# Graph network, four sum layers: one-hots built by ScalarE, and a wait on GpSimd's queue after every second group

## The chip, the cores and the metric

The kernel is one program on one core of a Trainium2 chip. The metric is the device time of one execution in microseconds (us). The kernel before takes 4943.15 us, the median of three runs (4942.18 to 4951.16).

## What is computed

A graph of N = 3125 nodes with 256 features and E = 53125 directed edges, sorted by destination, passes through seven edge layers: one attention layer with 8 heads and edge features, three layers that average over the incoming edges (each followed by two matrix products), one layer that sums over the incoming edges with degree norms, and two attention layers with 4 heads. After four of the stages stands a residual with a layer norm. Cut to what matters for the change, each of the four middle layers needs a segment sum:

```
msg = x[src]                                       # one row of 256 floats for each edge
agg = jax.ops.segment_sum(msg, dst, num_segments=n)
mean = agg / jnp.maximum(deg, 1.0)[:, None]        # layers 1 to 3; layer 4 sums, with norms outside
```

## The kernel before

All is float32. The edges are padded to 53248 and cut into 416 tiles of 128 edges; 8 tiles make a group (T = 8), 52 groups a layer (NG = 52). The padding edges stand at the end of the last group, and `lay_out` gives them source node 0. LAYERS lists the layers: number 0 is "gat_edge" (8 heads), numbers 1 to 4 are "sum", numbers 5 and 6 are "gat" (4 heads). Between layers runs a node stage (`node_pe`, `node_act`, `node_dve`), which makes the table of the next layer; the table is written to DRAM, and the next layer's gathers wait for that.

The engines run queues of their own, written out by hand and tied by counting semaphores. In a sum layer, for group g:

- GpSimd (its part of the program, L1827) issues 8 indirect DMAs, each a gather of 128 rows of 1 KB, `rows<-table,src_idx`. There are four buffers of rows; ahead of a group's gathers it waits until the group four before has freed its buffer (`rows_free`). `rests(kind, g, k)` says after which gather GpSimd waits until that gather and all before it in the buffer have landed: in the gat_edge layer after each fourth (k % 4 == 3), in the others never. `wait_alone` is a wait followed by a semaphore increment of its own.
- VectorE, in `sum_dve`, goes step by step: `hot_group(g + 1)`, then `add_group(g)`. `hot_group` makes the eight 128x128 one-hot tiles of the next group by one comparison of `iota` with `local` (the edge's node less the group's first node), one instruction of 128x1024 (L1359); in layer 1 it also copies the inverse degrees (L1358). `add_group` adds the group's sums to the accumulator `acc` (L1323), then counts up `windows_done` and `rows_free`.
- TensorE, in `sum_pe`, waits for the rows, for windows_done of the group two before and for the one-hots (`tile_ready`), multiplies one-hots by rows (L633, 8 products in float32, 16 records), waits for ScalarE's copy and transposes the sums (L640).
- ScalarE, in `sum_act`, copies the sums out of PSUM (L1043, in layer 1 after L1041).

The one-hots have two buffers, `sum_hot`, in the tile `attr`. A group whose edges span more than 128 nodes runs a further window, in which VectorE makes its own one-hots. The 4-head layers make theirs on ScalarE (`hot` in `gat_act`): eight activations Abs(local - iota) (L994), then one Relu(1 - x) over the eight (L998).

Of the kernel before, what the change touches and what calls it, by code (L numbers as in the profile page):

```python
# [28 lines left out]
ALU = mybir.AluOpType  # L29
ACT = mybir.ActivationFunctionType  # L30
# [3 lines left out]
P = 128  # L34
# [15 lines left out]
T = 8  # L50
NG = TILES // T
# [31 lines left out]
def is_last(g):  # L83
    return isinstance(g, int) and g == NG - 1


def gnn_program(nc, a, out, stop):
    last_stage = NL - 1 if stop is None else stop
    ctx = ExitStack()
    with ctx:  # L90
        def sb(name, shape, dt=F32):
            return ctx.enter_context(nc.sbuf_tensor(name, shape, dt))

        def sem(name):
            return ctx.enter_context(nc.semaphore(name))
# [16 lines left out]
        bias = sb("bias", [P, 7, FC])  # L112
# [3 lines left out]
        iota = sb("iota", [P, T * P])  # L116
# [4 lines left out]
        unit = sb("unit", [P, 1])  # L121
# [10 lines left out]
        local = sb("local", [P, TILES])  # L132
# [34 lines left out]
        sum_hot = attr_all[:, :].rearrange("p (b t n) -> p b t n", b=2, t=T)  # L167
# [92 lines left out]
        tile_ready = sem("tile_ready")  # L260
        sum_ready = sem("sum_ready")
        added = sem("added")
        onehot_ready = sem("onehot_ready")
        windows_done = sem("windows_done")
# [5 lines left out]
        more_nodes = sem("more_nodes")  # L270
        more_copied = sem("more_copied")
        hot_step = sem("hot_step")
        rescaled = sem("rescaled")
        al_ready = sem("al_ready")
        alT_ready = sem("alT_ready")
# [82 lines left out]
        def sum_loop(eng, step):  # L358

            for j in range(SUM_BUFS):  # L360
                step(j, 0, j)
            with eng.Fori(1, NG // SUM_BUFS - 1) as i:
                for j in range(SUM_BUFS):
                    step(SUM_BUFS * i + j, i, j)
            for j in range(SUM_BUFS):
                step(NG - SUM_BUFS + j, NG // SUM_BUFS - 1, j)
# [61 lines left out]
        def src_rows(l, par):  # L428
            kind, _, W = LAYERS[l]
            at = par * T * (W if kind == "sum" else TW)  # L430
            return rows[:, at:at + T * W].rearrange("p (t w) -> p t w", t=T)
# [5 lines left out]
        def rests(kind, g, k):  # L437

            if kind == "gat_edge":
                return k % 4 == 3  # L440
            return False

        def gat_loop(eng, step, chain=None, per=0):
# [177 lines left out]
        def sum_pe(pe, l, turns, sum_turns):  # L621
            mm = nc.tensor.matmul
            pe.wait_ge(row_out, ROWS * (l + 1))
            mean = l in MEAN_LAYERS

            def turned_inverse(into, row):

                mm(into, row, one[:, :], start=True, stop=True)

            def node_sums_of(par):  # L630

                for k in range(T):
                    ins = mm(node_ps[par % 2], sum_hot[:, par % 2, k, :], src_rows(l, par)[:, k, 0:D],  # L633
                             start=k == 0, stop=k == T - 1)
                return ins

            def turned(par):

                for f in range(FC):
                    ins = nc.tensor.transpose(sum_ps[par % 2][f], node_sums[:, par % 2, f * P:(f + 1) * P], ident[:, :])  # L640
                return ins

            def sum_group(g, h, par):
                rows_landed(pe, l, par, h)
                pe.wait_ge(windows_done, NG * l + g - 1)
                pe.wait_ge(tile_ready, NG * (l - 1) + g + 1)
                if l == MEAN_LAYERS[0]:
                    pe.wait_ge(inverse_ready, g + 1)
                    turned_inverse(ps[:, 0, par:par + 1], inverse_row[par % 2])
                node_sums_of(par).then_inc(node_ready, 1)  # L650
                pe.wait_ge(node_copied, NG * l + g + 1)
                turned(par).then_inc(sum_ready, 1)

                def window(w):
                    pe.wait_ge(more_ready, turns.now() + 1)
                    if mean:
                        turned_inverse(ps[:, 1, 0:1], inverse_row[2])
                    node_sums_of(par).then_inc(more_nodes, 1)
                    pe.wait_ge(more_copied, sum_turns.now() + 1)
                    turned(par).then_inc(more_summed, 1)  # L660
                    turns.next()
                    sum_turns.next()
                further_windows(pe, g, window)

            sum_loop(pe, sum_group)
# [368 lines left out]

        def sum_act(act, l):

            def step(g, h, par):
                act.wait_ge(windows_done, NG * l + g - 1)
                wait_alone(act, node_ready, NG * l + g + 1)
                if l == MEAN_LAYERS[0]:  # L1040
                    nc.scalar.activation(mean_of[:, bass.ds(g, 1)], ps[:, 0, par:par + 1], ACT.Copy).then_inc(mean_held, 1)  # L1041
                    wait_alone(act, mean_held, g + 1)
                nc.scalar.activation(node_sums[:, par % 2, :], node_ps[par % 2], ACT.Copy,  # L1043
                                     scale=mean_of[:, bass.ds(g, 1)] if l in MEAN_LAYERS else 1.0).then_inc(node_copied, 1)

            sum_loop(act, step)

        def node_act(act, s):
# [263 lines left out]
        def sum_dve(dve, l, turns, sum_turns):  # L1312
            V = nc.vector
            node_reg = dve.alloc_register(f"node{l}")

            def make_onehot(g, k, w, par):

                return V.tensor_scalar(sum_hot[:, par % 2, k, :], iota[:, 0:P] if w is None else iota[:, bass.ds(w * P, P)],
                                       local[:, bass.ds(g * T + k, 1)], None, ALU.is_equal)

            def add_window(node, par):
                win = acc[:, :, bass.ds(node, P)]
                return V.tensor_tensor(win, win, sums_ps[par % 2], ALU.add)  # L1323

            def add_group(g, par):

                node = V.value_load(base[0:1, bass.ds(g, 1)], min_val=0, max_val=N)
                dve.wait_ge(added, NG * l + g + 1)
                dve.wait_ge(sum_ready, NG * l + g + 1)
                add_window(node, par).then_inc(added, 1)  # L1330

                def window(w):
                    start = V.value_load(base[0:1, bass.ds(g, 1)], min_val=0, max_val=N)
                    dve.reg_mov(node_reg, start + w * P)
                    if l in MEAN_LAYERS:
                        V.tensor_copy(inverse_row[2], inv_row[:, bass.ds(V.snap(node_reg, min_val=0, max_val=N), P)])
                    for k in range(T):
                        ins = make_onehot(g, k, w, par)
                    ins.then_inc(more_ready, 1)
                    dve.wait_ge(more_nodes, sum_turns.now() + 1)  # L1340
                    if l in MEAN_LAYERS:
                        ins = V.tensor_scalar(node_sums[:, par % 2, :], node_ps[par % 2], ps[:, 1, 0:1], None, ALU.mult)
                    else:
                        ins = V.tensor_copy(node_sums[:, par % 2, :], node_ps[par % 2])
                    ins.then_inc(more_copied, 1)
                    sum_turns.next()
                    dve.wait_ge(more_summed, turns.now() + 1)
                    add_window(V.snap(node_reg, min_val=0, max_val=N), par).then_inc(more_added, 1)
                    dve.wait_ge(more_added, turns.now() + 1)
                    turns.next()  # L1350
                further_windows(dve, g, window)
                dve.sem_inc(windows_done, 1)
                dve.sem_inc(rows_free, 1)

            def hot_group(g, par):
                if l == MEAN_LAYERS[0]:
                    node = V.value_load(base[0:1, bass.ds(g, 1)], min_val=0, max_val=N)
                    V.tensor_copy(inverse_row[par % 2], inv_row[:, bass.ds(node, P)]).then_inc(inverse_ready, 1)  # L1358
                V.tensor_tensor(sum_hot[:, par % 2, :, :], iota[:, 0:P].unsqueeze(1).broadcast_to([P, T, P]),  # L1359
                                local[:, bass.ds(g * T, T)].unsqueeze(2).broadcast_to([P, T, P]), ALU.is_equal).then_inc(tile_ready, 1)  # L1360

            def step(g, h, par):
                if not is_last(g):
                    hot_group(g + 1, par + 1)
                add_group(g, par)

            if l in MEAN_LAYERS:
                for b in range(2):
                    dve.wait_ge(deg_held[b], 16 * ((NCH + 1 - b) // 2))
            hot_group(0, 0)  # L1370
            sum_loop(dve, step)

        def gat_dve(dve, l, ch, turns, sum_turns):
# [657 lines left out]
```

## Time and profile before

| | us |
|---|---|
| median of three runs | 4943.15 |
| the profiled execution | 4947.41 |
| its span, first to last instruction | 4945.6 |
| TensorE busy | 3484.1 |
| VectorE busy | 2010.9 |
| ScalarE busy | 1161.3 |
| GpSimd busy | 2930.7 |

All rows come from that one profiled execution, whose time outside the span is 1.8 us. PE is a TensorE matmul, PEld its weight load, DVE VectorE, ACT ScalarE, POOL GpSimd, SP SyncE; a q behind a name is the engine's sequencer. "issue" is time in which the engine waited for nothing that the profile shows. PEclk is the granted TensorE clock as a share of full speed. A busy engine need not be the bound, and idle time of an engine that isn't the bound costs nothing.

### The profile page before, as it was taken

Reading aid. Unit: us, or ns where it says so; the run is one execution under the profiler, and the core shown is the slowest. Engines: PE = TensorE matmul, PEld = TensorE weight load, DVE = VectorE, ACT = ScalarE, POOL = GpSimd, SP = SyncE. Lnnn points to the kernel's source line nnn. Section 1 sums busy time; section 2 is a strip of 40 time slices with the busy share of each in tenths; the row PEclk is TensorE's granted clock in tenths of the full one; section 3 lists DMA queues with packets and bytes.
Section 4 is the critical chain, followed back from the end, with each engine's and each line's share of the span. In section 5 each row is a group of like instructions: output and inputs, shape, how many; then the busy total and the mean of one; then the engine's idle time right before and its main releaser. Section 6 shows DMA issues by size and latency. Waiting matters only on the chain.

```text
span 4945.6 us, 60862 instructions
## 1 busy us (share of the span) xinstructions
PE 3484.1 (70%) x14500; PEld 2402.4 (49%) x14501; DVE 2010.9 (41%) x4393; ACT 1161.3 (23%) x3026; POOL 2930.7 (59%) x3013
## 2 busy tenths in 40 slices
PE   4888888875666755656556685666758887588885
PEld 3555555544544544444444454444445554355553
DVE  3777777641111111111111151111346666566666
ACT  1444434310000100001000010000154443444442
POOL 1444555407777377774777716777357774477760
PEclk6888888877777877778877777666778787688876
DMA  6555555403333233332333313333235553355540
GB/s 189 158 157 157 159 159 158 123 23 98 99 101 100 79 101 100 102 102 80 100 99 101 100 40 102 102 103 103 61 108 139 137 138 94 89 139 138 139 118 27
DMA packets 280484, 546.82 MB, mean 111 GB/s; under 512 B 72515, under 2 KB 161655, under 8 KB 280223
## 3 DMA queue, kind: packets, MB, share of 16 engines
q0 software_dynamic: 140416, 391.24, 28.8%
q1 hardware_dynamic: 139807, 152.86, 10.6%
q14 instruction: 190, 1.56, 0.1%
q8 instruction: 71, 1.16, 0.1%
HBM read 512.47 MB, written 31.37 MB: 110 GB/s over the span
## 4 chain that ended last, share of the span: by engine, by line
POOL 43%; issue 18%; PE 17%; DMA 9%; DVE 9%; ACT 1%; DVEq 1%; SPq 1%; POOLq 0%; ACTq 0%
POOL rows L1827 43%; DMA rows<-table,src_idx 9%; PE ps L717 6%; PE ps L878 3%; PE ps L858 2%; PE ps L828 2%; DVE rows L1431 2%; PE ps L681 1%; PE ps L820 1%; DVE inv L1537 1%; ACT norm L1026 1%; DVE attr L1386 1%; DVEq L1436 1%; DVE ps L1420 1%; DVE segmax L1420 1%
## 5 line engine op out<-in xcount | busy, mean ns | idle before, releaser
L1827 POOL DMA_INDIRECT rows<-table,src_idx x2912 | 2891.8, 993 | 1702.9 <-issue 843.1
L633 PE MATMUL ps<-rows,attr 128*128 128x256 f32 x3328 | 1215.5, 544 | 572.9 <-DMA rows<-table,src_idx 518.1
L633 PEld LDWEIGHTS ps<-rows,attr 128*128 128x128 f32 x3328 | 929.0, 286 | 814.3 <-issue 327.8
L1323 DVE TENSOR_TENSOR acc<-acc,ps 128x256 f32 x208 | 87.7, 422 | 1649.7 <-PE ps L640 1649.7
L1359 DVE TENSOR_TENSOR attr<-iota,local 128x1024 f32<-128x1024 f32 x208 | 254.8, 1226 | 205.3 <-issue 136.3
L717 PE MATMUL ps<-rows,attr 128*128 128x260 f32 x832 | 311.1, 524 | 37.9 <-DVE rows L1431 37.9
L1043 ACT ACTIVATE rows<-ps,mean_of 128x256 f32<-128x256 f32 x156 | 73.8, 473 | 1065.4 <-PE ps L633 1058.7
L717 PE MATMUL ps<-rows,w_roots 128*128 128x260 f32 x832 | 296.3, 504 | 28.9 <-DVE rows L1431 28.1
L505 PE MATMUL ps<-rT,attr 128*128 128x272 f32 x832 | 293.3, 484 | 8.2 <-DVE norm L1149 5.8
L540 PE MATMUL ps<-rows,rT 128*128 128x272 f32 x832 | 279.9, 492 | 12.1 <-DVE rows L1203 12.1
L1431 DVE TENSOR_TENSOR rows<-rows,ps 128x1024 f32<-128x1024 f32 x208 | 249.2, 1198 | 2.6 <-ACT rows L1006 1.4
L717 PEld LDWEIGHTS ps<-rows,attr 128*128 128x128 f32 x832 | 199.0, 257 | 91.6 <-DVE rows L1431 40.4
L717 PEld LDWEIGHTS ps<-rows,w_roots 128*128 128x128 f32 x832 | 191.7, 247 | 80.4 <-DVE rows L1431 30.3
L540 PEld LDWEIGHTS ps<-rows,rT 128*128 128x128 f32 x832 | 186.6, 236 | 65.1 <-DVE rows L1203 13.8
L505 PEld LDWEIGHTS ps<-rT,attr 128*128 128x128 f32 x832 | 176.3, 229 | 67.2 <-issue 29.5
L640 PE MATMUL ps<-ident,rows 128*128 128x128 f32 x416 | 91.1, 301 | 156.4 <-ACT rows L1043 156.4
L1149 DVE TENSOR_TENSOR norm<-rT,ps 128x528 f32<-128x528 f32 x208 | 143.6, 691 | 129.5 <-PE ps L505 125.5
L933 ACT ACTIVATE rT<-ps 128x512 f32<-128x512 f32 x208 | 124.2, 597 | 290.2 <-PE ps L492 288.9
L994 ACT ACTIVATE w_roots<-iota,local 128x128 f32<-128x128 f32 x416 | 127.2, 388 | 177.9 <-DVEq L1474 177.9
L994 ACT ACTIVATE attr<-iota,local 128x128 f32<-128x128 f32 x416 | 127.2, 387 | 157.8 <-DVEq L1474 157.8
L640 PEld LDWEIGHTS ps<-ident,rows 128*128 128x128 f32 x416 | 41.8, 141 | 239.8 <-ACT rows L1043 239.8
L1155 DVE TENSOR_REDUCE al<-norm 128x16 f32<-128x528 f32 x208 | 143.6, 690 | 1.9
(226 smaller groups left out, 3948.9 us busy)
## 6 DMA issues: line engine op xcount, KB each, us to landing
rT<-table SPq DMA_DIRECT2D x416, 136.0 KB, 2.6
rows<-table,src_idx POOLq DMA_INDIRECT x2912
high_rows<-in_tiles SPq DMA_DIRECT2D x156, 256.0 KB, 3.4
table<-rows SPq DMA_DIRECT2D x24, 512.0 KB, 2.9
table<-rows SPq DMA_DIRECT2D x12, 528.0 KB, 3.0
pens<-pen_rows SPq DMA_DIRECT2D x52, 96.2 KB
pens<-pen_rows SPq DMA_DIRECT2D x104, 48.1 KB
attr_parts<-acc SPq DMA_DIRECT2D x9, 416.0 KB
```

The source lines that it names most:

```text
L505: ins = mm(ps[:, i, 0:TW], edge_turned[:, par, k, :], spans[:, k, :], start=True, stop=True)
L540: ins = mm(edge_node_ps[par], edge_hot[par][:, k, :], src_rows(l, b)[:, k, 0:TW], start=k == 0, stop=k == T - 1)
L633: ins = mm(node_ps[par % 2], sum_hot[:, par % 2, k, :], src_rows(l, par)[:, k, 0:D], start=k == 0, stop=k == T - 1)
L640: ins = nc.tensor.transpose(sum_ps[par % 2][f], node_sums[:, par % 2, f * P:(f + 1) * P], ident[:, :])
L717: ins = mm(gat_node_ps[par], gat_hot[par][:, k, :], src_rows(l, b)[:, k, 0:D + H], start=k == 0, stop=k == T - 1)
L878: ins = mm(into, x[:, f, k * P:(k + 1) * P], w_table[s + 1][:, f, 0:w], start=f == 0, stop=f == 1)
L994: ins = nc.scalar.activation(gat_hot[par][:, k, :], iota[:, 0:P], ACT.Abs, scale=-1.0, bias=local[:, bass.ds(g * T + k, 1)])
L1149: V.tensor_tensor(prod[:, q % 2, :, :], enc[:, q % 2, :, :], h_ps[:, :, H:TW], ALU.mult).then_inc(prod_ready, 1)
L1155: V.tensor_reduce(grid(al)[:, 2 * q:2 * q + 2, :], prod[:, q % 2, :, :].rearrange("p t (h d) -> p t h d", h=H), AX.X, ALU.add).then_inc(re ...
L1359: V.tensor_tensor(sum_hot[:, par % 2, :, :], iota[:, 0:P].unsqueeze(1).broadcast_to([P, T, P]), local[:, bass.ds(g * T, T)].unsqueeze(2).b ...
L1431: V.tensor_tensor(x[:, :, 0:D].rearrange("p t (h d) -> p t h d", h=H), x[:, :, 0:D].rearrange("p t (h d) -> p t h d", h=H), gat_ex_ps[b % ...
L1827: pool.indirect_dma_start(src_rows(l, par)[:, k, :], None, tables[l][:, :], bass.IndirectOffsetOnAxis(ap=src_idx[:, g * T + k:g * T + k + ...
```

## The change

In the sum layers the one-hots are no longer made by VectorE. `sum_act` gets a `hot(g, par)` of the form that the 4-head layers have, run for group 0 ahead of the loop and for group g + 1 ahead of the copy of group g; it takes over the wait on windows_done. `hot_group` becomes `inverse_group` and keeps the copies of layer 1. TensorE gets one more wait, on `added`, for the group two before. `rests` is true in sum layers after the last gather (k = 7) of every odd group, so that GpSimd waits there until the eight tiles of rows of that group have landed. The further windows, the node stages and the other layers stay as they are.

```diff
--- before.py
+++ after.py
@@ -270,6 +270,7 @@
         more_nodes = sem("more_nodes")
         more_copied = sem("more_copied")
         hot_step = sem("hot_step")
+        sum_hot_step = sem("sum_hot_step")
         rescaled = sem("rescaled")
         al_ready = sem("al_ready")
         alT_ready = sem("alT_ready")
@@ -438,6 +439,8 @@
 
             if kind == "gat_edge":
                 return k % 4 == 3
+            if kind == "sum":
+                return k == T - 1 and g % 2 == 1
             return False
 
         def gat_loop(eng, step, chain=None, per=0):
@@ -643,6 +646,7 @@
             def sum_group(g, h, par):
                 rows_landed(pe, l, par, h)
                 pe.wait_ge(windows_done, NG * l + g - 1)
+                pe.wait_ge(added, NG * l + g)
                 pe.wait_ge(tile_ready, NG * (l - 1) + g + 1)
                 if l == MEAN_LAYERS[0]:
                     pe.wait_ge(inverse_ready, g + 1)
@@ -1034,8 +1038,19 @@
 
         def sum_act(act, l):
 
+            def hot(g, par):
+                act.wait_ge(windows_done, NG * l + g - 1)
+                for k in range(T):
+                    ins = nc.scalar.activation(sum_hot[:, par % 2, k, :], iota[:, 0:P], ACT.Abs, scale=-1.0,
+                                               bias=local[:, bass.ds(g * T + k, 1)])
+                ins.then_inc(sum_hot_step, 1)
+                act.wait_ge(sum_hot_step, NG * (l - 1) + g + 1)
+                nc.scalar.activation(sum_hot[:, par % 2, :, :], sum_hot[:, par % 2, :, :], ACT.Relu, scale=-1.0,
+                                     bias=unit[:, :]).then_inc(tile_ready, 1)
+
             def step(g, h, par):
-                act.wait_ge(windows_done, NG * l + g - 1)
+                if not is_last(g):
+                    hot(g + 1, par + 1)
                 wait_alone(act, node_ready, NG * l + g + 1)
                 if l == MEAN_LAYERS[0]:
                     nc.scalar.activation(mean_of[:, bass.ds(g, 1)], ps[:, 0, par:par + 1], ACT.Copy).then_inc(mean_held, 1)
@@ -1043,6 +1058,7 @@
                 nc.scalar.activation(node_sums[:, par % 2, :], node_ps[par % 2], ACT.Copy,
                                      scale=mean_of[:, bass.ds(g, 1)] if l in MEAN_LAYERS else 1.0).then_inc(node_copied, 1)
 
+            hot(0, 0)
             sum_loop(act, step)
 
         def node_act(act, s):
@@ -1352,22 +1368,20 @@
                 dve.sem_inc(windows_done, 1)
                 dve.sem_inc(rows_free, 1)
 
-            def hot_group(g, par):
+            def inverse_group(g, par):
                 if l == MEAN_LAYERS[0]:
                     node = V.value_load(base[0:1, bass.ds(g, 1)], min_val=0, max_val=N)
                     V.tensor_copy(inverse_row[par % 2], inv_row[:, bass.ds(node, P)]).then_inc(inverse_ready, 1)
-                V.tensor_tensor(sum_hot[:, par % 2, :, :], iota[:, 0:P].unsqueeze(1).broadcast_to([P, T, P]),
-                                local[:, bass.ds(g * T, T)].unsqueeze(2).broadcast_to([P, T, P]), ALU.is_equal).then_inc(tile_ready, 1)
 
             def step(g, h, par):
                 if not is_last(g):
-                    hot_group(g + 1, par + 1)
+                    inverse_group(g + 1, par + 1)
                 add_group(g, par)
 
             if l in MEAN_LAYERS:
                 for b in range(2):
                     dve.wait_ge(deg_held[b], 16 * ((NCH + 1 - b) // 2))
-            hot_group(0, 0)
+            inverse_group(0, 0)
             sum_loop(dve, step)
 
         def gat_dve(dve, l, ch, turns, sum_turns):
```

## Rows read from the trace of the kernel before

**Rows 1.** Page, part 4 (chain that ended last) and part 5 (costliest groups).

```profile
POOL 43%; issue 18%; PE 17%; DMA 9%; DVE 9%; ACT 1%; DVEq 1%; SPq 1%; POOLq 0%; ACTq 0%
...
L1827 POOL DMA_INDIRECT rows<-table,src_idx x2912 | 2891.8, 993 | 1702.9 <-issue 843.1
...
L1359 DVE TENSOR_TENSOR attr<-iota,local 128x1024 f32<-128x1024 f32 x208 | 254.8, 1226 | 205.3 <-issue 136.3
```

**Rows 2.** Sum layers: length, busy PE, PEld, DVE, ACT, POOL (instructions), clock, DMA share, GB/s.

```profile
1120.40:1665.70 545.30, 341.89 (x1020) 259.74 (x1020) 89.50 (x151) 32.87 (x102) 418.78 (x416) 0.74 0.35 100
1725.60:2264.60 539.00, 309.57 (x918) 230.32 (x918) 82.98 (x101) 24.14 (x51) 412.57 (x416) 0.74 0.35 101
2323.30:2866.90 543.60, 316.54 (x918) 235.34 (x918) 82.84 (x101) 24.14 (x51) 417.19 (x416) 0.76 0.35 100
2983.00:3515.20 532.20, 335.35 (x918) 249.00 (x918) 83.04 (x101) 19.54 (x51) 405.71 (x416) 0.69 0.36 104
```

**Rows 3.** Line L1827, the whole kernel: durations in ns, min/median/max.

```profile
L1827 POOL DMA_INDIRECT rows<-table,src_idx x2912: 940/946/1999, 90.0 to 4801.9; - x195
```

**Rows 4.** Waits of GpSimd in layer 2: in total, times, longest.

```profile
POOL rows L1827 <- issue: 126.4, 415, 0.3
POOL rows L1827 <- DMA table<-rows: 60.0, 1, 60.0
```

**Rows 5.** Timeline in layer 2, groups 44 to 46: start, length, instruction, idle before.

```profile
2192.63 1.23 DVE L1359 TENSOR_TENSOR attr<-iota,local 128x1024 f32<-128x1024 f32 x1 [1.20 <-issue]
2193.04 1.63 POOL L1827 DMA_INDIRECT rows<-table,src_idx  x1 [0.30 <-issue]
...
2194.97 0.95 POOL L1827 DMA_INDIRECT rows<-table,src_idx  x1 [0.30 <-issue]
...
2201.18 0.42 DVE L1323 TENSOR_TENSOR acc<-acc,ps 128x256 f32 x1 [7.33 <-PE ps L640]
2201.22 0.95 POOL L1827 DMA_INDIRECT rows<-table,src_idx  x1 [0.30 <-issue]
...
2202.51 1.23 DVE L1359 TENSOR_TENSOR attr<-iota,local 128x1024 f32<-128x1024 f32 x1 [0.90 <-issue]
2203.73 0.95 POOL L1827 DMA_INDIRECT rows<-table,src_idx  x1 [0.30 <-issue]
...
2204.17 6.07 PE L633 MATMUL ps<-rows,attr 128*128 128x256 f32 x16 [3.19 <-DMA rows<-table,src_idx]
...
2210.44 0.47 ACT L1043 ACTIVATE rows<-ps,mean_of 128x256 f32<-128x256 f32 x1 [9.95 <-PE ps L633]
```

**Rows 6.** ScalarE and GpSimd in a 4-head layer, timeline.

```profile
4008.53 2.44 ACT L994 ACTIVATE attr<-iota,local 128x128 f32<-128x128 f32 x8 [3.12 <-DVEq L1474]
...
4009.16 0.94 POOL L1827 DMA_INDIRECT rows<-table,src_idx  x1 [0.30 <-issue]
...
4010.41 0.95 POOL L1827 DMA_INDIRECT rows<-table,src_idx  x1 [0.30 <-issue]
4011.01 1.15 ACT L998 ACTIVATE attr<-attr,unit 128x1024 f32<-128x1024 f32 x1
...
4011.66 0.95 POOL L1827 DMA_INDIRECT rows<-table,src_idx  x1 [0.30 <-issue]
```

**Rows 7.** Chain in order of time, end of the gat_edge layer: start, length, what.

```profile
957.59 0.08 issue
...
957.68 0.76 issue
...
962.88 2.77 DMA rows<-table,src_idx
...
970.20 3.66 DMA rows<-table,src_idx
```

**Rows 8.** Waits of GpSimd in the whole gat_edge layer.

```profile
POOL rows L1827 <- DMA rows<-table,src_idx: 335.1, 101, 4.6
```

**Rows 9.** Chain around the last gather of layer 2.

```profile
2263.64 3.84 DMA rows<-table,src_idx
```

## The prediction

> **What bounds the kernel now.** I read the page first. GpSimd holds 43% of the chain that ended last, under one line, L1827, the gathers; VectorE's one-hots, L1359, are 208 instructions of 1226 ns and not in that chain [rows 1]. So the question is what GpSimd does in the four sum layers, and I went on to the windows of these layers, first gather to last: 545.3, 539.0, 543.6 and 532.2 us [rows 2]. In each GpSimd works 406 to 419 us on 416 gathers. What it waits for stands in the table of its waits: in layer 2 nothing but the table at the start and 415 times 0.3 us of its own issue [rows 4]. No buffer and no engine ever holds it. The pace of a layer is therefore the pace of one queue: a gather has a median of 946 ns [rows 3], and 0.30 us until the next one makes 1.25 us; 416 of them make 520 us. What a layer has above 520 us is in the gathers themselves: the longest is 1999 ns [rows 3].
>
> The timeline shows where that comes from. At 2192.63 VectorE starts L1359, 1.23 us long; the gather that starts at 2193.04, inside it, takes 1.63 us where its neighbours take 0.95. The L1359 at 2202.51 also meets gathers, and the one at 2203.73 shows that not each meeting costs [rows 5]. The sum of the surplus is had from the windows: 418.78 + 412.57 + 417.19 + 405.71 = 1654.25 us busy, less 4 x 416 x 0.946 = 1574.1, is 80 us [rows 2, 3]. The other VectorE instruction of a group, L1323 at 2201.18, overlaps the gather at 2201.22, which stays at 0.95 [rows 5].
>
> TensorE is not the bound: in the group shown it starts at 2204.17, 2.0 us after the last gather of its group ended (2201.22 + 0.95 = 2202.17), and its products end 6.07 us later; then ScalarE copies [rows 5]. With transposes and add that is under 9 us of a period of over 10. Its clock of 0.69 to 0.76 in these layers [rows 2] is thus hidden, except in the last group of a layer.
>
> **The change, part by part.**
>
> *Removed: L1359 from VectorE.* The 80 us of surplus go, in so far as L1359 causes them all. In layer 1 the copies L1358 stay; they are far shorter. I take 80 and bound it by 70 and 84 (84 when 0.30 us of issue also shrinks a little). If each of the 208 instructions held GpSimd for its whole 1.23 us [rows 1], the removal would be worth 256 us; the rows have 80 us of lengthening in all, 0.39 us for each instruction, so I don't use that sum (rival E). The Trainium skill (SBUF — State Buffer, "SBUF: two separate sides") has such a rule: VectorE with two SBUF inputs and a GpSimd operation that reads SBUF exclude each other, and "the other fully blocks".
>
> *Added: one-hots on ScalarE.* Eight Abs take 2.44 us and the Relu 1.15 us in a 4-head layer [rows 6], 3.6 us a group. ScalarE is busy for 20 to 33 us of a sum layer [rows 2], so there is room. It stands ahead of the copy of group g on the same queue, and TensorE waits for that copy. It can start when the add of group g - 1 is done, about when L1359 started: 2202.51. It would end at 2206.1; the copy is wanted at 2210.24 when the products end [rows 5], so 4.1 us are left. Even if the products ran in half the time, the copy would be wanted at 2207.2 and 1.1 us are left. Cost 0. Without that cover it would shift TensorE by at most a few us in a group, and TensorE has over 1 us in each and four row buffers ahead of GpSimd. Does it lengthen gathers as L1359 did? In the 4-head layer the gathers at 4009.16, 4010.41 and 4011.66 run under Abs and Relu and take 0.94, 0.95 and 0.95 [rows 6]. Cost 0.
>
> *Moved and added waits.* The wait on windows_done moves with the one-hots and asks for the group before instead of two before; that is the add at 2201.18, long done. TensorE's wait on added asks for the add of the group two before, done some 10 us earlier. Cost 0 both.
>
> *Added: the rest of GpSimd after each odd group.* This is on the path that sets the end. Behind the wait on the same queue stand the eight gathers of the next group, and behind these TensorE. Nothing of a rest can be made up later, since GpSimd never has slack: it issues back to back. There are 26 rests a layer; the one after group 51 has no gather behind it (the next waits for the table of the next layer anyway), so 25 x 4 = 100 count. The price of one: the gat_edge layer has such rests. At its end, with little other DMA traffic, a gather lands 2.77 us after its start, 1.82 us after the end of its record [rows 7]. Then GpSimd needs 0.08 us for the second wait (the one for a free buffer, which here always follows, as k = 7) and 0.76 us before the gather starts [rows 7], with 0.06 us of sequencer between: 0.90 us. The gap is 2.73 us in place of 0.30, so a rest costs 2.43 us, and 100 cost 243 us.
>
> The bounds: at the low side, the rows of a group in the sum layers let TensorE start 2.0 us after the last gather [rows 5]; these rows could have landed a little before 1.82, and I take a gap of 2.55, which makes 225 us. At the high side stand all 101 rests of the gat_edge layer, 335.1 us, a mean of 3.32 [rows 8]; half of them have no second wait, so 3.4 us, which makes 310 us. These run beside the loads that SP issues in that layer; the sum layers have none (a DMA share of 0.35, all of it gathers) [rows 2], so I stay with the undisturbed one. Higher still is the last gather of layer 2, 3.84 us from start to landing [rows 9], and that of gat_edge with 3.66 [rows 7]. With 2.89 us after the record and 0.90 a rest would cost 3.49 and all of them 349 us. But the last gather of a layer is the one in which 123 of the 128 edges are padding and read row 0, so I hold it for slow by its addresses. If it is the empty queue that makes it slow, this is the price; it is a rival below.
>
> The Trainium skill (DMA: Bandwidth & Descriptors, "Anatomy of one DMA — SWDGE (gpsimd) path") gives about 2.0 us + bytes / 436e3 for such a DMA. For 128 KB that is an estimate of 2.3 us; counted from the end of the record, the rests would cost 100 x (2.3 + 0.9 - 0.3) = 290 us, and the kernel would take some 5153. The row shows 1.82 for it, and the row decides.
>
> **The sum.** -80 + 243 = +163 us. On the profiled execution: 4947.41 + 163 = 5110. The median of the runs is 4.3 us lower, so 4943.15 + 163 = **5106 us**. In the same way 225 - 84 = +141 gives 5084, and 310 - 70 = +240 gives 5183.
>
> **The rivals.**
>
> *A. The rests cost what they cost on average in the gat_edge layer, or what the last gather shows.* For it: 101 rests there against my two rows, and 3.66 and 3.84 us for gathers with nothing behind them [rows 7 to 9]. Against it: TensorE's start 2.0 us after the last gather in the middle of a layer [rows 5], and no SP traffic. Time: 4943 + 230 = 5173, at most 4943 + 349 - 80 = 5212. Chance 0.22. A landing between the two lies inside the range.
>
> *B. Faster: the rests are absorbed.* The mechanism: 1.25 us is then not the time that GpSimd needs to write the descriptors of a gather but the pace at which a full queue takes them; after a rest the queue is empty, the next gathers come faster and make up for the wait. It decides from the point where a rest costs less than 0.8 us net (80 us over 100 rests). If all of it is absorbed, only the 80 us count: 4863. For it: gathers run back to back at one constant pace. Against it: the gathers behind the rests of the gat_edge layer are included in the same median of 946 ns [rows 3], and the DMA engines are busy for a third of the time [rows 2]. Chance 0.05.
>
> *C. The change does not do what it says: the lengthening stays.* ScalarE's one-hots, or L1323 and L1358, would then lengthen the gathers as much: 4943 + 243 = 5186. Against it the gathers of 0.94 and 0.95 in rows 6. Chance 0.04.
>
> *D. The late one-hot.* ScalarE's 3.6 us fall behind the products after all, and TensorE's chain of some 8.9 us becomes 12.5 us, 25.0 for two groups against GpSimd's 20 + 2.7 = 22.7 us. That is 26 x 4 x 2.3 = 240 us above the forecast: 5346. It needs the add of group g - 1 to be over 4 us later than in rows 5. Chance 0.02.
>
> *E. Faster: L1359 holds GpSimd in full.* The mechanism is that of the first part, 208 x 1.23 = 256 us given back against 243 us of rests: 4930. Against it: 416 gathers at 1.25 us already fill 520 us of each layer, so there is no place where another 176 us could be lost today. Chance 0.01.
>
> **How the numbers follow.** The forecast, 5084 to 5140 around 5106, has 0.65, A 0.22, B 0.05, C 0.04, D 0.02, E 0.01, and 0.01 that gain and rests cancel. B and E are faster, the cancelling is no change, all others are slower. For 8 in 10 I go from 5075 to 5185, which holds the forecast, the average of gat_edge and nearly C, and leaves out the dearest rest and B. A difference of under 0.2%, 10 us, can't be told from no change. Faster by more: 0.06; within: 0.01; slower: 0.93.
>
> **What the changed profile would show.** The gathers in the sum layers all at 0.95 (busy 394 us a layer in place of 406 to 419): the first step is right. GpSimd's waits with about 25 in each layer for rows<-table: their mean is the price; 2.7 us is right, 3.4 is rival A, under 1.1 is B. Sum layers of some 580 us, 520 + 25 x 2.43, each. Pitches between gathers of under 1.25 us after a rest would show B. ScalarE's copy starting later than the end of the products would show D. The prediction is wrong if the landing in an empty queue is not what the one undisturbed rest shows, or if VectorE's remaining instructions take over the lengthening.

## The result

The changed kernel takes 5147.49 us (median of 8 runs, 5128.79 to 5154.45) against 4942.67 us (8 runs): 204.8 us more, a ratio of 1.0409 (95% interval 1.0392 to 1.0425). Its profiled execution took 5152.09 us with a span of 5150.0 us, 204.4 us more than the span before.

The page of the changed kernel, busy times and chain (the gathers are now L1841, the one-hots on ScalarE L1044 and L1048):

```profile
PE 3465.3 (67%) x14500; PEld 2388.2 (46%) x14501; DVE 1764.3 (34%) x4185; ACT 1909.6 (37%) x4898; POOL 2852.6 (55%) x3013
...
POOL 38%; issue 20%; PE 16%; DMA 15%; DVE 8%; ACT 1%; DVEq 1%; SPq 1%; POOLq 0%; ACTq 0%
...
L1841 POOL DMA_INDIRECT rows<-table,src_idx x2912 | 2813.7, 966 | 1989.1 <-issue 843.9
...
L1044 ACT ACTIVATE attr<-iota,local 128x128 f32<-128x128 f32 x1664 | 508.3, 388 | 360.3 <-DVEq L1368 360.3
...
L1048 ACT ACTIVATE attr<-attr,unit 128x1024 f32<-128x1024 f32 x208 | 238.6, 1147 | 6.7
```

Against [rows 1] GpSimd's share of the chain fell from 43% to 38%, and a gather takes 966 ns on average instead of 993: the gathers are shorter. The DMA's share of the chain rose from 9% to 15%: the waits for landings are now on it.

The four sum layers from first to last gather (columns as in [rows 2]: length, busy PE, PEld, DVE, ACT, POOL, clock, DMA share, GB/s):

```profile
1129.50:1715.30 585.80, 332.97 (x1020) 253.58 (x1020) 32.34 (x100) 215.74 (x561) 393.26 (x416) 0.73 0.32 93
1775.50:2362.90 587.40, 315.79 (x918) 234.76 (x918) 21.49 (x51) 207.08 (x510) 393.16 (x416) 0.73 0.32 93
2424.20:3015.20 591.00, 314.39 (x918) 233.90 (x918) 21.22 (x51) 207.20 (x510) 393.14 (x416) 0.73 0.32 92
3135.20:3722.40 587.20, 313.20 (x918) 232.86 (x918) 21.50 (x51) 202.44 (x510) 393.16 (x416) 0.73 0.33 94
```

GpSimd is busy for 393 us in each, which is 416 gathers of 945 ns on average; none is longer than 0.97 us. Yet the layers are longer than in [rows 2], by 40.5, 48.4, 47.4 and 55.0 us, 191 us together. GpSimd's waits in layer 2 (in total, times, longest) say where this is:

```profile
POOL rows L1841 <- issue: 125.0, 390, 1.9
POOL rows L1841 <- DMA rows<-table,src_idx: 69.1, 25, 4.3
```

25 rests take 69.1 us, 2.76 us each on average and 4.3 at the longest, where [rows 4] has none. And the longest "issue" gap is 1.9 us where it was 0.3. The timeline shows one of these, behind a rest (start, length, instruction, idle before it):

```profile
1840.61 0.95 POOL L1841 DMA_INDIRECT rows<-table,src_idx  x1 [0.30 <-issue]
1844.26 0.94 POOL L1841 DMA_INDIRECT rows<-table,src_idx  x1 [2.70 <-DMA rows<-table,src_idx]
1847.06 0.94 POOL L1841 DMA_INDIRECT rows<-table,src_idx  x1 [1.86 <-issue]
1848.31 0.95 POOL L1841 DMA_INDIRECT rows<-table,src_idx  x1 [0.30 <-issue]
```

The gather at 1844.26 starts 2.70 us after the one before ended; then, with nothing to wait for, the next one comes after 1.86 us instead of 0.30. In the four layers there are 17 such short gaps, each just behind the first gather after a rest, and one every 96 gathers.

The sum of the trace: the surplus of the gathers (what each takes above 946 ns, added up) falls from 81.8 us, put at 82.6 in the expectations below, to 0.5; 100 rests with a mean gap of 2.765 us instead of 0.30 cost 246.5 us; 17 short gaps of 1.86 instead of 0.30 cost 26.5 us. -81.3 + 246.5 + 26.5 = 191.7 us against the 191 measured in the layers. The other 13 us of this pair of executions lie outside them: 9 us up to the first gather of layer 1 and 7 in the three node stages between the sum layers, less 3 behind the last of them. The other traces don't repeat the 9 us: layer 1 starts at 1120.4 us in the kernel before, at 1129.6 here and at 1119.7 to 1124.9 in the executions below.

### The profile page after: what moved, and what is told of

It is laid out like the page before. It is cut to its first block, busy times and chain, and to the rows that moved or that the text cites. A ratio compares the mean times of both kernels' runs of the same rounds, so it can differ in the third digit from the quotient of the medians.

```text
span 5150.0 us, 64016 instructions
## 1 busy us (share of the span) xinstructions
PE 3465.3 (67%) x14500; PEld 2388.2 (46%) x14501; DVE 1764.3 (34%) x4185; ACT 1909.6 (37%) x4898; POOL 2852.6 (55%) x3013
## 3 DMA queue, kind: packets, MB, share of 16 engines
q14 instruction: 194, 1.59, 0.1%
## 4 chain that ended last, share of the span: by engine, by line
POOL 38%; issue 20%; PE 16%; DMA 15%; DVE 8%; ACT 1%; DVEq 1%; SPq 1%; POOLq 0%; ACTq 0%
POOL rows L1841 38%; DMA rows<-table,src_idx 14%; PE ps L721 5%; PE ps L882 2%; PE ps L862 2%; PE ps L832 2%; DVE rows L1445 1%; PE ps L685 1%; PE ps L824 1%; DVE inv L1551 1%; PE ps L636 1%; ACT norm L1030 1%; DVE attr L1400 1%; PE ps L843 1%; DVE ps L1434 0%
## 5 line engine op out<-in xcount | busy, mean ns | idle before, releaser
L1841 POOL DMA_INDIRECT rows<-table,src_idx x2912 | 2813.7, 966 | 1989.1 <-issue 843.9
L636 PE MATMUL ps<-rows,attr 128*128 128x256 f32 x3328 | 1190.6, 535 | 739.2 <-DMA rows<-table,src_idx 714.2
L636 PEld LDWEIGHTS ps<-rows,attr 128*128 128x128 f32 x3328 | 911.3, 281 | 973.4 <-issue 578.0
L1044 ACT ACTIVATE attr<-iota,local 128x128 f32<-128x128 f32 x1664 | 508.3, 388 | 360.3 <-DVEq L1368 360.3
L1048 ACT ACTIVATE attr<-attr,unit 128x1024 f32<-128x1024 f32 x208 | 238.6, 1147 | 6.7
L721 PEld LDWEIGHTS ps<-rows,attr 128*128 128x128 f32 x832 | 194.2, 251 | 89.3 <-DVE rows L1445 38.6
L998 ACT ACTIVATE attr<-iota,local 128x128 f32<-128x128 f32 x416 | 127.1, 388 | 158.0 <-DVEq L1488 158.0
```

The lines of the kernel that those rows point to most:

```text
L721: ins = mm(gat_node_ps[par], gat_hot[par][:, k, :], src_rows(l, b)[:, k, 0:D + H], start=k == 0, stop=k == T - 1)
L998: ins = nc.scalar.activation(gat_hot[par][:, k, :], iota[:, 0:P], ACT.Abs, scale=-1.0, bias=local[:, bass.ds(g * T + k, 1)])
L1044: ins = nc.scalar.activation(sum_hot[:, par % 2, k, :], iota[:, 0:P], ACT.Abs, scale=-1.0, bias=local[:, bass.ds(g * T + k, 1)])
L1048: nc.scalar.activation(sum_hot[:, par % 2, :, :], sum_hot[:, par % 2, :, :], ACT.Relu, scale=-1.0, bias=unit[:, :]).then_inc(tile_ready, 1)
L1841: pool.indirect_dma_start(src_rows(l, par)[:, k, :], None, tables[l][:, :], bass.IndirectOffsetOnAxis(ap=src_idx[:, g * T + k:g * T + k + ...
```

## Experiments

All times are medians of two to five executions, with the ratio to the kernel before run beside them and its 95% interval.

### The two halves by themselves

**One-hots on ScalarE alone.** The changed kernel less this edit:

```diff
-            if kind == "sum":
-                return k == T - 1 and g % 2 == 1
```

> The one-hots on ScalarE alone; GpSimd never rests in a sum layer. Theory (two separate terms: the lengthening of the gathers goes, the rests are added): the sum layers of the kernel before have 82.6 us of gathers longer than 946 ns, and none is left, so 4942.7 - 82 = 4861 us. No gap over 0.5 us between gathers in the sum layers. Rival (the rests are there because back-to-back gathers without VectorE's brake congest their queue): gathers or landings grow, TensorE starts later than 2 us after the last gather, and the time is 4900 us or more.

Measured: 4870.45 us, ratio 0.9841 (0.9819 to 0.9863). The sum layers, same columns:

```profile
1119.70:1640.60 520.90, 338.84 (x1020) 257.59 (x1020) 32.62 (x100) 215.77 (x561) 394.22 (x416) 0.74 0.37 105
1700.80:2221.70 520.90, 308.15 (x918) 229.43 (x918) 21.53 (x51) 207.01 (x510) 394.27 (x416) 0.77 0.37 105
2281.00:2801.80 520.80, 314.86 (x918) 233.89 (x918) 21.52 (x51) 207.18 (x510) 394.16 (x416) 0.76 0.37 105
2917.30:3438.20 520.90, 312.62 (x918) 232.63 (x918) 21.51 (x51) 202.48 (x510) 394.17 (x416) 0.76 0.37 106
```

All four are 520.8 or 520.9 us long: 416 gathers at 1.25 us and nothing else. There is no gap over 0.5 us in them. The layers give back 77 us against [rows 2], and 1.59% of 4945 us is 79. The rests were not needed to keep the queue from congestion. ScalarE's 3.6 us a group, 202 to 216 us busy a layer, cost nothing.

**Rests alone.** The kernel before plus this edit:

```diff
+            if kind == "sum":
+                return k == T - 1 and g % 2 == 1
```

> The kernel before with the rests alone; VectorE makes the one-hots. Theory of plain addition: 100 rests of 2.76 us in place of 0.30 us (246 us) and the short gaps of 1.86 us seen in the changed kernel (17 x 1.56 = 27 us), so 4942.7 + 273 = 5216 us. Rival (the two parts overlap: VectorE's comparison of 1.23 us falls into GpSimd's gap in every second group, where it lengthens nothing): the lengthening is about halved to 40 us and the time is about 5175 us.

Measured: 5196.43 us, ratio 1.0505 (1.0483 to 1.0526), 250 us more. The trace has 100 rests of 2.73 us, 17 short gaps, 14 of them of 1.85 or 1.86 us and three of 0.9, and 69.8 us of lengthened gathers where there were 81.8: 243 + 23.6 - 12 = 254.6 us. So the parts overlap, but by 12 us and not by half; the median lies between the two expectations, some 20 us from each. Its layers 1 and 3:

```profile
1124.90:1734.40 609.50, 328.04 (x1020) 250.53 (x1020) 89.19 (x150) 32.91 (x102) 419.27 (x416) 0.73 0.31 90
...
2457.00:3060.50 603.50, 311.10 (x918) 231.52 (x918) 82.77 (x101) 24.18 (x51) 408.15 (x416) 0.74 0.32 90
```

GpSimd is busy for 419 and 408 us here, 393 in the changed kernel: the lengthening is VectorE's, whatever the rests do. One of the comparisons did fall into a gap, as the rival had it, and the next one did not:

```profile
1862.24 1.23 DVE L1361 TENSOR_TENSOR attr<-iota,local 128x1024 f32<-128x1024 f32 x1 [1.16 <-issue]
...
1863.56 0.94 POOL L1829 DMA_INDIRECT rows<-table,src_idx  x1 [2.70 <-DMA rows<-table,src_idx]
...
1872.02 1.23 DVE L1361 TENSOR_TENSOR attr<-iota,local 128x1024 f32<-128x1024 f32 x1 [0.82 <-issue]
1872.61 1.46 POOL L1829 DMA_INDIRECT rows<-table,src_idx  x1 [0.30 <-issue]
1874.37 0.94 POOL L1829 DMA_INDIRECT rows<-table,src_idx  x1 [0.30 <-issue]
```

The first L1361 (the comparison) lies in the gap before 1863.56; the second meets the gather at 1872.61, which takes 1.46 us. The comparisons in which a gather starts fall from 200 to 123 of 208, but each of these costs more, 0.55 us on average instead of 0.41, so little is saved.

The two halves do not quite add up to the whole: -1.59% and +5.05% make 3.46%, and the changed kernel has 4.09%, which is 31 us more. The overlap of 12 us and the three shorter gaps, 3 us, explain about half of it; the other 16 us are no more than the intervals of the three ratios allow.

### What a rest costs

**Waiting for rows that have long landed.** The same instructions on GpSimd's queue, another thing waited for:

```diff
                         if rests(kind, g, k):
-                            wait_alone(pool, src_landed[par], LANDED_BEFORE[l][par] + g // ROW_BUFS[l] * 16 * T + 16 * (k + 1))
+                            q = g if kind == "gat_edge" else g - 1
+                            wait_alone(pool, src_landed[q % ROW_BUFS[l]],
+                                       LANDED_BEFORE[l][q % ROW_BUFS[l]] + q // ROW_BUFS[l] * 16 * T + 16 * (k + 1))
```

> As the changed kernel, with the same instructions on GpSimd's queue, but after an odd group GpSimd waits for the rows of the group before, issued 10 us earlier, and not for those of the same group. Theory (a rest costs the landing and the start after it, not the instructions): no gap over 0.5 us, 4861 us as without rests. Rival (a semaphore wait of any kind stops the queue for 0.8 us): 100 x 0.8 = 80 us more, 4941 us.

Measured: 4866.87 us, ratio 0.9839 (0.9817 to 0.9861), the same as with no rests. Its waits in layer 2:

```profile
POOL rows L1841 <- issue: 126.4, 415, 0.3
```

415 issues, the longest 0.3 us. A wait whose semaphore has already reached its value costs nothing here; what costs is to empty the queue: the landing of the last gather and the start after it. The chain of the changed kernel around the rest shown above (start, length, what) takes it apart:

```profile
1840.61 2.78 DMA rows<-table,src_idx
...
1843.43 0.08 issue
...
1843.53 0.73 issue
...
1845.20 1.86 issue
```

Start to landing 2.78 us, of which 0.95 us are the gather's own record; then 0.08 us for the second wait and 0.73 us until the next gather starts.

**More and fewer rests.** After every fourth group, and after every group:

```diff
-                return k == T - 1 and g % 2 == 1
+                return k == T - 1 and g % 4 == 3
```

> As the changed kernel with the rests after every fourth group (g % 4 = 3): 12 a layer with gathers behind them. Theory (each rest has its own price, and the short gaps come wherever a rest stands just ahead of each 96th gather, which is so here too): 4868 us without rests, plus 48 x 2.45 = 118, plus 17 x 1.56 = 27, is 5013 us. Rival (the price depends on how much is in flight before a rest, so fewer rests cost more each): 3 us or more for each, over 5040 us.

```diff
-                return k == T - 1 and g % 2 == 1
+                return k == T - 1
```

> As the changed kernel with a rest after every group: 51 a layer with gathers behind them. Theory (the price of a rest is fixed): 4868 + 204 x 2.45 + 27 = 5395 us, 250 us above the changed kernel. Rival (part of a rest is hidden once TensorE or ScalarE wait as well): under 5350 us.

Measured: 4983.23 us, ratio 1.0079 (1.0057 to 1.0101), and 5382.34 us, ratio 1.0886 (1.0862 to 1.0910). Against 0.9841 without rests these are 2.38% and 10.45% of 4946 us, 118 and 517 us. 48 rests with a mean of 2.75 us give 48 x 2.45 = 118 us; 204 of 2.69 us and 17 short gaps give 488 + 27 = 515 us. The waits of GpSimd in layer 2, with a rest after every fourth group and after every group:

```profile
POOL rows L1841 <- DMA rows<-table,src_idx: 32.8, 12, 3.4
```

```profile
POOL rows L1841 <- DMA rows<-table,src_idx: 133.6, 50, 2.7
```

(The 51st rest of the second is booked under "issue".) The price of a rest is the same within 3% for 12, 25 or 51 a layer; both rivals fall. My own number for every fourth group was 30 us too high: I had counted 17 short gaps, and this trace has none. Every 96th gather lies 16 gathers away from any rest there, which I had worked out wrongly; the miss speaks for the explanation that follows.

### The short gaps

**Rests after even groups.**

```diff
-                return k == T - 1 and g % 2 == 1
+                return k == T - 1 and g % 2 == 0 and g > 0
```

> As the changed kernel, but the rests stand after the even groups 2 to 50 instead of the odd ones: again 25 in a layer with gathers behind them. The short gaps of 1.86 us come every 96 gathers, each time just behind the first gather after a rest. Theory (they are seen only because a rest stands right before that place): with the rests 8 gathers earlier or later they are gone, 17 x 1.56 = 27 us less: about 5120 us. Rival (they belong to the place in the queue and to rests as such): they stay, 5147 us.

Measured: 5116.56 us, ratio 1.0342 (1.0320 to 1.0363). The layers:

```profile
1123.00:1703.90 580.90, 334.98 (x1020) 255.26 (x1020) 32.68 (x101) 215.80 (x561) 393.97 (x416) 0.74 0.33 94
1766.30:2348.30 582.00, 315.42 (x918) 234.83 (x918) 21.52 (x51) 206.75 (x509) 393.99 (x416) 0.74 0.33 94
2407.10:2989.60 582.50, 315.05 (x918) 234.50 (x918) 21.52 (x51) 207.08 (x510) 394.05 (x416) 0.74 0.33 94
3104.80:3687.40 582.60, 317.98 (x918) 236.43 (x918) 21.51 (x51) 202.41 (x510) 394.00 (x416) 0.73 0.33 95
```

They have 25 rests each with means of 2.72 to 2.79 us, as before, and no short gap. 4 x 520.8 + 246 = 2329 us, and the four lengths make 2328. Moving the same number of rests by eight gathers is worth 0.67% or 33 us by the ratios, 23 us by the layers. So something that comes once in 96 gathers is hidden while the queue holds work and shows as 1.56 us when a rest has just emptied it. With a rest after every group the 17 gaps are there again, at the same places in the queue; without rests the 17 gathers at these places start 0.30 us after the one before, like all others. What it is that comes every 96 gathers no run shows; the same period stands in the gat_edge layer of the kernel before, with four such gaps, of which the last lies 96 gathers ahead of the first in layer 1, although that layer has four times as many rests for 96 gathers, which speaks for a count of gathers rather than of instructions. That remains an argument.

### What lengthens the gathers, and the last gather

**Eight comparisons with one tensor input, on VectorE.** The kernel before with:

```diff
-                V.tensor_tensor(sum_hot[:, par % 2, :, :], iota[:, 0:P].unsqueeze(1).broadcast_to([P, T, P]),
-                                local[:, bass.ds(g * T, T)].unsqueeze(2).broadcast_to([P, T, P]), ALU.is_equal).then_inc(tile_ready, 1)
+                for k in range(T):
+                    ins = make_onehot(g, k, None, par)
+                ins.then_inc(tile_ready, 1)
```

> The kernel before, its one comparison of two tensors (1.23 us, 128x1024) replaced on VectorE by eight comparisons of iota with one value for each partition (128x128), as its further windows use. Theory (what lengthens the gathers is the second tensor read from SBUF for 1.23 us): the lengthening of 82 us is gone, about 4862 us. Rival (any VectorE work of this kind from SBUF to SBUF blocks them): eight short instructions lengthen the gathers by about as much, 0.3 to 0.4 us a group, 4925 to 4945 us.

Measured: 4871.27 us, ratio 0.9850 (0.9830 to 0.9870), as fast as with ScalarE's one-hots. One group of it:

```profile
1814.32 0.94 POOL L1828 DMA_INDIRECT rows<-table,src_idx  x1 [0.30 <-issue]
1815.26 1.66 DVE L1318 TENSOR_SCALAR attr<-iota,local 128x128 f32<-128x128 f32 x8 [0.82 <-issue]
1815.57 0.99 POOL L1828 DMA_INDIRECT rows<-table,src_idx  x1 [0.30 <-issue]
...
1816.87 0.95 POOL L1828 DMA_INDIRECT rows<-table,src_idx  x1 [0.30 <-issue]
...
1823.77 1.66 DVE L1318 TENSOR_SCALAR attr<-iota,local 128x128 f32<-128x128 f32 x8 [0.88 <-issue]
1824.37 0.95 POOL L1828 DMA_INDIRECT rows<-table,src_idx  x1 [0.30 <-issue]
```

The eight comparisons keep VectorE for 1.66 us, longer than the one of 1.23 us in [rows 5], and the gathers under them take 0.99 and 0.95 us. In all four layers the lengthening is 9.6 us instead of 81.8. So it isn't VectorE at work, nor its bytes, and it could be taken from VectorE's queue by a change of form, without ScalarE. The remedy isn't perfect: two gathers of layer 1, each with a copy of L1358 and the eight comparisons behind it on VectorE meanwhile, took 2.43 and 2.23 us.

What the long comparison does to a gather stands in the trace of the kernel before. In its sum layers no gather that was under way when L1359 began is longer than 0.98 us. Of the gathers that start inside L1359, at least 0.06 us after its start and over 0.2 us ahead of its end, there are 151, and every one of them ends 0.81 to 0.84 us after the end of L1359, however early it started. In [rows 5] the comparison of 2192.63 ends at 2193.86, and the gather of 2193.04 at 2194.67; in the run with the rests alone, above, the two ends are 1873.25 and 1874.07. A gather is held until the comparison is over, and pays what is left of it, less 0.13 us. That is at most 1.05 us and, over the 208 comparisons, 0.39 us on average.

The run with eight comparisons changes two things at once, the second tensor input and the length of one instruction. The 4-head layers of the kernel before have instructions that differ in one of them:

```profile
3674.57 1.18 DVE L1431 TENSOR_TENSOR rows<-rows,ps 128x1024 f32<-128x1024 f32 x1
3674.74 0.94 POOL L1827 DMA_INDIRECT rows<-table,src_idx  x1 [0.30 <-issue]
...
3699.96 0.46 DVE L1386 TENSOR_SCALAR attr<-high_rows,rank 128x1024 bf16<-128x1024 bf16 x1
3700.03 1.22 POOL L1827 DMA_INDIRECT rows<-table,src_idx  x1 [0.30 <-issue]
```

L1431 is as long as L1359 and has two tensor inputs, but one of them lies in PSUM (`ps`); 191 of the 208 have a gather start inside them, and none is lengthened by more than 0.02 us. So length alone does nothing here. L1386 has one tensor input, in SBUF and in bf16, and holds a gather in the same way: the one at 3700.03 ends 0.83 us after it, and so, within 0.01 us, do all 13 that meet it alone and start in its first 0.25 us. So a second tensor input isn't needed either. In these rows the form of the instruction and where its inputs lie go with whether it holds a gather, and its length with how long. Why eight short ones of 128x128 in float32 hold so little, whether by their form or because a gather slips in between two of them, no run shows.

**Padding edges that read spread rows.** One-hots on ScalarE alone, with:

```diff
-    src_p = np.concatenate([src, np.zeros(PAD_E - E, src.dtype)])
+    src_p = np.concatenate([src, np.arange(PAD_E - E, dtype=src.dtype) * 25])
```

> As the one-hots on ScalarE alone, with the source nodes of the 123 padding edges set to nodes 0, 25, 50 ... instead of node 0 for all; these edges have no part in the output. Theory (the last gather of a layer lands 2.9 us after its end and not 1.8 because it reads one row 123 times): the last landing comes down by 1 us in each of up to seven layers, 4868 - 5 = 4863 us, within what can be told; in the trace 2.9 us from start to landing instead of 3.8. Rival (it is late because nothing is queued behind it): 3.8 us as before, 4868 us.

Measured: 4865.38 us, ratio 0.9837 (0.9820 to 0.9853); the time can't be told from 0.9841. The trace can. The last gather of layer 4 without and with it, in the chain (start, length to landing):

```profile
3437.12 3.82 DMA rows<-table,src_idx
```

```profile
3437.61 2.73 DMA rows<-table,src_idx
```

In the four sum layers it took 3.50, 3.84, 3.53 and 3.82 us to land, and takes 2.77, 3.32, 2.75 and 2.73. The queue is as empty behind it in both, so it was the one row read 123 times, 0.8 us a layer on average (0.5 to 1.1). This is the lowest median of the study, 1.6% below the kernel before and 5.5% below the changed one, and the only step of it that the time shows is the one-hots.

## Why the prediction was right, and where it was short

The forecast was 5106 us in a range of 5075 to 5185; the median is 5147. The direction and the two mechanisms held; what fell short is the sum, which lacked a term. The median lies inside the range but 7 us above the narrower one, 5084 to 5140, that the prediction gave 0.65.

- **The bound.** Right. GpSimd's queue sets the pace of the sum layers; where no gather is lengthened, a layer is 416 gathers at 1.25 us plus the gaps, to within 1 us.
- **L1359 removed, 80 us.** Right: the surplus was 81.8 us, 81.3 of it went, and the half by itself is worth 1.6%, 79 us. Rival E's 256 us would need each comparison to cost its whole length. It costs only what is left of it when a gather starts, so E fell. The Trainium skill (SBUF — State Buffer, "SBUF: two separate sides") says that of a VectorE instruction with two SBUF inputs and a GpSimd one that reads SBUF, the later "fully blocks". The trace agrees for a gather that starts second: 151 of 151 wait for the end of L1359. The other way round it shows nothing of the kind: the 151 comparisons that begin while a gather is under way take 1.20 to 1.25 us like the rest. Of the prediction's rows, the gather at 2203.73 touches the comparison by only 0.01 us and proves little. A better one is the gather that started at 2202.48, 0.03 us ahead of the comparison, and took 0.95.
- **One-hots on ScalarE, 0 us.** Right: no lengthened gather under them, and no wait behind them. Rivals C and D fell.
- **The moved and added waits, 0 us.** Right; a wait on something long done costs nothing on GpSimd either.
- **The price of a rest, 2.43 us.** Nearly right: 2.465 us, 246.5 us for the 100 that count. The one undisturbed rest at the end of the gat_edge layer was the right row to take. The average of that layer, rival A, would have given 310 us, and the last gather of a layer 349 us; the latter was slow by its addresses, as the run with spread rows showed, not by the empty queue behind it. The prediction's other estimate, 5153 us, lies nearer to the median only by luck: it takes 2.3 us from the end of the record to the landing, where the chain of the changed kernel has 1.83, and lacks the short gaps.
- **What was missing.** The 17 short gaps, 26.5 us. "Nothing of a rest can be made up later" was right, but a rest also exposes something that a full queue hides. The kernel before had four of these gaps in its gat_edge layer, of 1.2 to 1.5 us, behind rests; its timeline would have shown them, and I read only the rests themselves there. 5106 + 26.5 + 3.5 - 1.3 for the terms above is 5135; 12 to 13 us are left to the median, about what the pair of traces has outside the sum layers. The interval of the ratio alone is 8 us to each side; whether these 13 us are chance or belong to the change stays open.
- **Rival B** fell for good: the gathers behind a rest come at 1.25 us like all others, but for the 17 short gaps, which are longer.

## What to carry to other kernels

Where one queue issues back to back, each wait for its own last transfer costs the whole time to landing plus the restart, and costs it in full; count these waits first, and ask what a full queue has been hiding. If something has to be waited for there, wait for the transfers of a group earlier: that was free. And before an operation moves to another engine, try the same operation in a form that doesn't disturb its neighbour: here eight short comparisons gave what the move gave. What counts there is the long instruction in which the neighbour's next one may start, not how busy the engine is.

## What the runs showed of the hardware

A gather of 128 rows of 1 KB keeps its record for 0.95 us and the next follows after 0.30 us, whether ScalarE is busy or not; a float32 VectorE comparison of 128x1024 with two SBUF inputs (1.23 us) holds a gather that starts inside it until the comparison ends, up to 1.05 us, and leaves one that had started before alone. An instruction as long with one input in PSUM holds none. Landing comes 1.8 us after the record's end, and a start from a standing queue takes another 0.9 us. Waiting for rows that landed long ago costs nothing that shows. Reading one row 123 times in a gather costs 0.8 us more on average. And once in 96 gathers something of 1.56 us happens in GpSimd's queue that is seen only when the queue has just run empty.
